# POOL's split of the next unit's gate shares, one step later

### What is the reference?

```python
def _L0_cond2_ref(x, h0, Wx, Wh, b):
    xW = jnp.einsum('ntd,dg->ntg', x, Wx) + b          # the gates' share of the input
    def step(carry, xw_t):
        prev_h, prev_c = carry
        a = xw_t + prev_h @ Wh
        i = jax.nn.sigmoid(a[:, :Hdim])
        f = jax.nn.sigmoid(a[:, Hdim:2 * Hdim])
        o = jax.nn.sigmoid(a[:, 2 * Hdim:3 * Hdim])
        g = jnp.tanh(a[:, 3 * Hdim:])
        next_c = f * prev_c + i * g
        next_h = o * jnp.tanh(next_c)
        return ((next_h, next_c), next_h)
    _, hs = jax.lax.scan(step, (h0, c0), jnp.swapaxes(xW, 0, 1))
    return jnp.swapaxes(hs, 0, 1)

def _L0_ffn_ref(x, router_w, router_b, expert_w, expert_b):
    hs = x.reshape(-1, h)
    probs = jax.nn.softmax(hs @ router_w + router_b, axis=-1)
    idx = jnp.argmax(probs, axis=-1)
    gate = jnp.take_along_axis(probs, idx[:, None], axis=-1)
    expert_out = jnp.einsum('th,ehd->ted', hs, expert_w) + expert_b
    dispatch = jax.nn.one_hot(idx, 8, dtype=hs.dtype) * gate
    return jnp.einsum('te,ted->td', dispatch, expert_out).reshape(b, s, h)

x = x + attention(mixture(x, cond_1024))
x = x + _L0_ffn_ref(_L0_cond2_ref(x, cond_1024, Wx, Wh, b), router_w, router_b, expert_w, expert_b)
```

### What does the change do?

For every piece the split on POOL is issued one step later than before: in steps 5, 6, 8, 9, 11, 12, 14 and 15 of the unit. The cast, the subtraction and their waits are the same. ACT's copy and PE's matmuls stay in the steps they had.

```diff
@@ recurrence, gpsimd: jobs(sub, par, i, routing, sharing)
                 if sharing:
                     for c in range(GC):
-                        if share_step(6 * c + 5) == i:
+                        if share_step(6 * c + 5) + 1 == i:
                             split_share(sub + 1, c, 1 - par)
```

### What did one profiled run look like?

One profiled execution on the slowest core, in us unless ns is written; L12 is line 12 of the kernel. 1 busy time (PEld: TensorE's weight loads), 2 busy tenths in 40 slices (PEclk: granted clock), 3 DMA queues, 4 the chain that ended last, 5 costly groups with the idle time before them and its releaser, 6 DMA issues. The chain is left out here.

```text
span 2934.8 us, 83875 instructions
## 1 busy us (share of the span) xinstructions
PE 2723.1 (93%) x29014; PEld 2187.2 (75%) x29014; DVE 2086.0 (71%) x7112; ACT 1427.2 (49%) x4214; POOL 668.7 (23%) x981
## 2 busy tenths in 40 slices
PE   3999999979999999999999979989888988888898
PEld 3788888858888898888888866666666666666665
DVE  6667667646766666766666657777777777777777
ACT  2455455446555555555555534444444444444443
POOL 2122134412222222222222212221212222222220
PEclk7999999989999999999999966565665556556656
DMA  3434334245545555655455400000000000000000
GB/s 125 140 132 136 126 136 154 72 154 192 187 157 185 181 173 159 203 174 173 158 187 189 160 31 6 7 7 7 5 7 7 6 7 7 7 7 7 7 6 7
DMA packets 130757, 278.02 MB, mean 95 GB/s; under 512 B 18119, under 2 KB 47047, under 8 KB 124329
## 3 DMA queue, kind: packets, MB, share of 16 engines
q1 hardware_dynamic: 123848, 252.66, 26.6%
q0 software_dynamic: 3584, 14.70, 1.3%
q10 hardware_dynamic: 3008, 6.39, 0.6%
HBM read 175.12 MB, written 98.57 MB: 93 GB/s over the span
## 5 line engine op out<-in xcount | busy, mean ns | idle before, releaser
L972 POOL TENSOR_TENSOR prob<-prob,rinv 128x512 f32<-128x512 f32 x256 | 259.7, 1041 | 831.5 <-DVE rinv L1018 829.8
L1408 ACT ACTIVATE forget<-f_ps 128x16 f32<-128x16 f32 x512 | 93.8, 183 | 478.3 <-DVE f_ps L1548 478.3
L1324 PE MATMUL ffn_ps<-weh,hs 128*128 128x512 f16 x512 | 273.1, 587 | 0.0
L908 ACT ACTIVATE prob<-prob,nmax 128x512 f32<-128x512 f32 x256 | 184.4, 721 | 164.7 <-DVE nmax L1010 164.7
L1443 POOL CAST now<-share 128x128 f16<-128x128 f32 x248 | 71.8, 290 | 633.1 <-ACT share L1386 425.5
L1025 DVE COPY dist<-dist_ps 128x320 f32<-128x320 f32 x256 | 124.7, 487 | 121.4 <-PE dist_ps L728 121.4
L1257 PE MATMUL f_ps<-hs,whl 128*128 128x8 f16 x2048 | 136.7, 172 | 65.1 <-DVE hs L1559 62.3
L1559 DVE TENSOR_TENSOR hs<-out_gate,tc 128x16 f16<-128x16 f32 x512 | 89.4, 175 | 132.9 <-ACT tc L1415 131.9
L1257 PE MATMUL gi_ps<-hs,whl 128*128 128x8 f16 x4096 | 179.9, 167 | 3.8 <-issue 3.8
L1265 PE MATMUL gi_ps<-hs,whh 128*128 128x16 f16 x4096 | 182.7, 173 | 0.0
L1536 DVE SCALAR_TENSOR_TENSOR acc<-ffn_ps,pick,acc 128x128 f32<-128x128 f32 x512 | 176.3, 346 | 7.3 <-PE ffn_ps L1324 2.1
(11 more groups left out here) (229 smaller groups left out, 8552.7 us busy)
## 6 DMA issues: line engine op xcount, KB each, us to landing
skew<-dist SPq DMA_DIRECT2D x256, 320.0 KB, 2.8
prob<-skew SPq DMA_DIRECT2D x256, 256.0 KB, 2.9
raw<-in_w_dram SPq DMA_DIRECT2D x48, 1024.0 KB, 5.0
part<-context SPq DMA_DIRECT2D x34, 1024.0 KB, 5.3
context<-split POOLq DMA_DIRECT2D x8, 1024.0 KB, 5.1
x_raw<-in_xT_dram SPq DMA_DIRECT2D x8, 512.0 KB, 5.4
x<-in_xT_dram ACTq DMA_DIRECT2D x4, 1024.0 KB, 9.2
raw_w<-in_wqkvo_dram SPq DMA_DIRECT2D x4, 1024.0 KB, 7.4
```

The source lines that it names most:

```text
L908: act.activation(prob[:, i, :], prob[:, i, :], ACT.Exp, scale=-1.0, bias=nmax[:, i:i + 1], accum_out=total[:, i:i + 1]).then_inc(exp_done, 1)
L972: pool.tensor_tensor(prob[:, i, :], prob[:, i, :], rinv[:, i:i + 1].to_broadcast([P, L]), ALU.mult).then_inc(prob_done, 1)
L1324: mm = pe.matmul(bank[:, :], hidden(par, part, k), w[:, k, cols], start=False, stop=(n == 6))
```

### What were the times without the change?

| | before |
|---|---|
| median of the runs | 2936.38 us |
| profiled execution, own time | 2936.92 us |
| its span | 2934.8 us |
| PE busy | 2723.1 us (93%) |
| DVE busy | 2086.0 us (71%) |
| ACT busy | 1427.2 us (49%) |
| POOL busy | 668.7 us (23%) |
| POOL cast L1443, 248 times | 71.8 us, 290 ns each |

### What did the forecast say?

The prediction took the LSTM recurrence (hidden state, PE products, DVE and ACT, hidden state) to bound the kernel. It summed 2936 + 27 for later products - 9 coming back = 2954 us, range 2943 to 2967.

### What happened to the run time?

Slower: a run takes 0.61% more time than it did.

The changed kernel takes 2957.06 us (median of 8 runs, 2953.73 to 2958.8), the kernel before took 2937.18 us beside it (8 runs). The ratio is 1.0061, 95% interval 1.0045 to 1.0077: 20 us slower by the medians. The forecast was 2954 us, range 2943 to 2967. Further down, one of the four runs with the last piece alone moved took 3037.1 us at a lower granted clock (0.76 of full speed, against 0.815 to 0.819 in the other three) and is left out of that kernel's median.

A forecast was written before the change was run, and what follows sets the result against it.

The forecast's parts named there:

- The delay of a passage: At the 16 passages from par 0 to par 1, PE's products start 1.7 us later: 27 us.
- Where it would not show: At the 15 passages back, the split fits into PE's 3.44 us stand for issue after the loop's jump: nothing counted.
- What comes back: Splits start up to 0.1 us earlier, hold DVE less, and one leaves the chain: 0.3 us per 31 units, 9 us.
- That POOL's subtraction is what holds DVE: In the LSTM steps, DVE's forget product took 0.41 us while POOL subtracted, ending 0.04 us after it.
- The strongest way to the other side: The splits' hold on DVE vanishes nearly everywhere: 0.13 us at 248 splits, 32 us against the 27, giving 2931 us.

### Why was the prediction right?

**The cause.** The 512 time steps form 32 units of 16, and two units are one turn of the loop. The change makes the kernel 20 us slower (2937.2 to 2957.1 us, ratio 1.0061, interval 1.0045 to 1.0077) because PE now stands at a unit's first step until POOL has split the last of that unit's eight pieces of the gates' input share. The passage between the two units of a turn is 1.74 us longer, 27.8 us over 16 passages. With the last piece alone one step later these 27.8 us were all there and the kernel took 2963.1 us. With the first six pieces alone later it took 2925.6 us, less than before. With all eight later, but PE waiting for the last two only ahead of the output gate, the passage was 0.89 us longer instead of 1.74, and the LSTM stage 13.1 us shorter than with the change.

**The delay of a passage.** The prediction added up the durations from the low f16 part of the hidden state over the split to PE's product and put the passage 1.7 us longer. Measured 1.75 in one passage, 1.74 on average. This worked because the slack was read first: in the kernel before, the last subtraction ended at 2272.22 and the product began at 2273.07, 0.85 us later, while a step is about 2.3 us. One step later could not fit.

**Where it would not show.** The prediction held that at the 15 passages from one turn to the next the late split would hide behind PE's stand after the loop's jump. For 13 of them that is so: they became 2.0 us shorter in sum (a single one takes 4.6 to 6.1 us with its step in the kernel before, so this sum is no sure gain). This step missed two, the one out of the first, written-out turn into the loop and the one out of the loop into the last turn, where nothing jumps back. They took 2.18 and 2.12 us before and 3.88 and 3.78 after, 3.4 us together. The rows for them were in the trace; the step took one jump for all 15.

**What comes back.** The prediction held that the splits would start earlier within their step and hold DVE's forget product (forget gate times cell) less, and that one split per unit would leave the chain. Both are in the traces. The low part of the hidden state released 206 of 248 casts in the kernel after, against 88 before, where ACT's copy released the others, and DVE's forget product took 112.2 us instead of 125.9. With the last piece alone moved it took 5.5 us less; with the six alone moved 9.9 us less, as those six subtractions ended 0.09 us earlier in their step (1.20 us after the low part and not 1.28). The size was low: 9 us were forecast, 11.9 came in steps 1 to 15, and 2.0 at the jumps. The sum of the stage is 27.8 + 3.4 - 2.0 - 11.9 = 17.3 us, where the forecast had 27 - 9 = 18 for the whole kernel; the rest of the 20 us lies behind these steps (1.8 us) or in the scatter of the runs. The missed 3.4 us and the larger return cancel by luck, so the total fits better than its terms.

**That POOL's subtraction is what holds DVE.** The prediction took that from one row, in which the forget product ended 0.04 us after the subtraction. In the kernel before this holds for 235 of the 248 subtractions: the forget product beside them took over 0.2 us and ended 0.035 to 0.040 us after them. With the subtraction left out and the old schedule kept, the forget product fell from 246 to 177 ns and the kernel to 2909.3 us. The timeline of the kernel before shows both kinds of DVE operation beside one subtraction:

```profile
2301.94 0.42 POOL L1445 TENSOR_TENSOR now<-share,now 128x128 f16<-128x128 f32 x1 [0.18 <-POOL now L1443]
2301.99 0.20 DVE L1548 TENSOR_REDUCE o_ps<-o_ps 128x16 f32<-128x32 f32 x1
2302.10 0.30 DVE L1552 TENSOR_TENSOR steps<-forget,cells 128x16 f32<-128x16 f32 x1
```

The sum of the output gate out of PSUM took 0.20 us, as everywhere, and the forget product, which reads two tensors in SBUF, 0.30, to 0.04 us after the subtraction's end. The Trainium skill says in "SBUF — State Buffer", section "Who interferes with whom", that a DVE instruction with two SBUF inputs contends with a GpSimd one that reads SBUF, and that the order of issue decides which of the two is blocked. The trace agrees: the forget product, issued while a subtraction ran, took up to 0.44 us, against 0.17 without one.

**The strongest way to the other side.** It was that the hold on DVE would vanish nearly everywhere, for 32 us. The hold is that large, 35.2 us of DVE time, but moving the splits by a step only moves them beside the same operation of the next step; 13.7 us of it went, and only taking the subtraction away removed it all. Even that was worth 27 us to the kernel (2936.4 to 2909.3) and not 32, since PE's side work hides part of it.

### What carries over to other kernels?

When work beside the critical path is put off by one step, look first at its last piece in the group: who waits for the whole group, and how much slack was between its end and that wait's other condition. All pieces but the last ones may gain (2925.6 us here, with the last two left in place) while the last alone costs more than all gain (2963.1 us). Count the passages of a loop by kind, inside the body, over the jump, and in and out of it, as a stand that hides behind a jump is exposed where the code is written out.

### What was not expected?

Which event releases POOL's operation moves DVE's time: with six pieces of a unit split one step later the mean distance from the low part of the hidden state to the cast went from 0.38 to 0.31 us, and DVE's forget product took 9.9 us less, although the later step has a forget product to hold just as the earlier one had. The kernel took 11 us less (ratio 0.9958, interval 0.9942 to 0.9973); 6.5 us of this lie in the steps beside these splits, and 2.4 at the jumps, which scatter.

The profile's releaser misleads at the jump. In the changed kernel PE's matmul after the jump has POOL as its releaser with 3.01 us of idle time, but POOL had ended 0.77 us earlier (2320.16), and the weight load ahead of it shows 3.51 us for issue. The distance from DVE's start on the low part of the hidden state to that load was no longer than before, 2.17 us against 2.27.

The time ahead of the LSTM stage was 8.5 us longer in one profiled execution of the kernel in which PE waits for the last two pieces ahead of the output gate, although its edits lay in that stage alone. The extra builds up in the first 600 us, and that kernel's ten runs fall into two groups, of 2938.8 to 2941.2 and of 2949.4 to 2955.5 us; why was not found.
